# Earlier square roots in a pipelined layer norm, and near attention products in one piece

**Profiler page.** The page is one execution under the profiler, slowest core; times in us unless marked ns, Lnnn a source line. Parts: engine busy times, 40 slices in busy tenths (PEclk is TensorE's granted clock), DMA queues, the critical chain, the costliest instruction groups (busy, mean ns, idle before and its releaser), DMA issues. The chain is left out here.

```text
span 1449.5 us, 23390 instructions
## 1 busy us (share of the span) xinstructions
PE 1060.1 (73%) x7440; PEld 801.9 (55%) x7440; DVE 1135.2 (78%) x2046; ACT 497.7 (34%) x1009; POOL 598.6 (41%) x444
## 2 busy tenths in 40 slices
PE   5646564564505998988579898989988998577776
PEld 4435454343402787887356565656666665355554
DVE  6779996963587787888587888889897989477776
ACT  4357675310043463333223323232323332223332
POOL 0100000007900147777307162534436180877775
PEclk9868888556756999999789999999999999789898
DMA  8136562999334114555456576757675767277765
GB/s 279 60 132 222 194 216 101 293 313 336 106 102 159 31 51 146 172 175 175 156 160 191 181 227 186 218 181 218 201 230 169 239 187 217 73 217 214 215 207 156
DMA packets 244967, 264.72 MB, mean 183 GB/s; under 512 B 22016, under 2 KB 229248, under 8 KB 242816
## 3 DMA queue, kind: packets, MB, share of 16 engines
q1 hardware_dynamic: 195808, 191.27, 42.3%
q10 hardware_dynamic: 36768, 38.54, 7.9%
q0 software_dynamic: 12288, 33.57, 7.3%
HBM read 166.57 MB, written 96.73 MB: 182 GB/s over the span
## 5 line engine op out<-in xcount | busy, mean ns | idle before, releaser
L1677 POOL TENSOR_TENSOR j_acc<-j_acc,j_pr 128x1024 f32<-128x1024 f32 x80 | 191.2, 2390 | 14.2 <-DVEq L1748 2.9
L1104 POOL DMA_INDIRECT slots_in<-g_xr,SIDX x128 | 144.7, 1130 | 70.7 <-issue 68.9
L1568 PEld LDWEIGHTS j_hp<-j_xT,j_wa 128*128 128x128 f32 x1280 | 156.6, 194 | 9.3 <-issue 5.9
L1568 PE MATMUL j_hp<-j_xT,j_wa 128*128 128x128 f32 x1280 | 157.2, 276 | 0.5 <-issue 0.5
L1832 POOL DMA_INDIRECT m_gt<-slots_out,GIDX x128 | 138.6, 1083 | 39.7 <-issue 38.7
L1677 POOL TENSOR_TENSOR j_acc<-j_pr 128x1024 f32<-128x1024 f32 x8 | 18.8, 2350 | 307.7 <-DVEq L1748 307.7
L1593 PE MATMUL j_slot<-V,SH 128*128 128x512 f32 x224 | 117.0, 642 | 23.5 <-DVE j_pr L1740 21.9
L1717 DVE TENSOR_REDUCE j_sc<-j_prod 128x32 f32<-128x1024 f32 x104 | 127.7, 1228 | 3.6
L1593 PE MATMUL j_slot<-K,SH 128*128 128x512 f32 x224 | 110.7, 612 | 17.9 <-PEq L1060 12.0
L1641 ACT COPY j_ob<-j_op 128x512 f32<-128x512 f32 x80 | 46.9, 586 | 193.6 <-PE j_op L1580 193.6
L557 PE MATMUL c_vtp<-ident,c_v 128*128 128x128 f32 x256 | 45.9, 354 | 90.4 <-DVE c_v L484 90.4
(11 more groups left out here) (298 smaller groups left out, 2425.1 us busy)
## 6 DMA issues: line engine op xcount, KB each, us to landing
j_wa<-in_L_ffn_W_dram SPq DMA_DIRECT2D x320, 128.0 KB
slots_in<-zero SPq DMA_DIRECT2D x20, 1024.0 KB, 5.3
j_xs<-slots_in SPq DMA_DIRECT2D x80, 256.0 KB, 3.1
j_wb<-in_L_ffn_W_dram SPq DMA_DIRECT2D x160, 128.0 KB, 2.5
slots_out<-j_ob ACTq DMA_DIRECT2D x80, 256.0 KB, 2.9
v_powers<-c_v SPq DMA_DIRECT2D x16, 1024.0 KB, 4.0
e_table<-padded_taps SPq DMA_DIRECT2D x32, 512.0 KB, 7.2
e_table<-v_powers SPq DMA_DIRECT2D x32, 512.0 KB, 6.2
```

Of the source, the lines that this page charges most:

```text
L1104: pool.indirect_dma_start(xs_dram, bass.IndirectOffsetOnAxis(SIDX[:, j, n:n + 1], 0), xr[j % RING][:], None, bounds_check=SLOTS - 1, oob_i ...
L1568: last = pe.matmul(hp[b][:, i, own], WA[b][:, t, i, d, :], xT[b][:, d, own], start=(d == 0), stop=(d == KD - 1))
L1677: pool.tensor_tensor(dst, first[:], PR[n % NPR][:], ALU.add).then_inc(folded, 1)
```

**Old kernel.**

- time, median of 3 runs: 1454.02 us (1451.19 to 1455.26)
- the profiled execution: 1451.28 us, span 1449.5 us
- TensorE (PE) matmul busy: 1060.1 us, 73%
- VectorE (DVE) busy: 1135.2 us, 78%
- ScalarE (ACT) busy: 497.7 us, 34%
- GpSimd (POOL) busy: 598.6 us, 41%
- first stage: 0 to about 75 us of the span
- attention and experts: about 714 to 1250 us of the span

**Computes.**

```python
def _layernorm(x, axis=-1, eps=1e-05):
    m = jnp.mean(x, axis=axis, keepdims=True)
    v = jnp.var(x, axis=axis, keepdims=True)
    return (x - m) / jnp.sqrt(v + eps)
...
x = L0_attn_x                                   # (1, 4096, 256), float32
xn = _layernorm(x, axis=-1)
s = _L0_attn_ref(xn, ...)
g = _silu(_L0_ffn_ref(xn, ...))
...
# _ripple, 8 heads of 32 features
offsets = jnp.concatenate([jnp.zeros((1,), jnp.int32), (2 ** jnp.arange(n_pow)).astype(jnp.int32)])
pos = jnp.arange(s, dtype=jnp.int32)[:, None] - offsets[None, :]
valid = pos >= 0
posc = jnp.clip(pos, 0)
kg = kh[:, :, posc]
vg = vh[:, :, posc]
sc = jnp.einsum('bhsd,bhskd->bhsk', qh, kg) / np.sqrt(d)
sc = jnp.where(valid[None, None], sc, -jnp.inf)
w = jax.nn.softmax(sc, axis=-1)
tele = jnp.einsum('bhsk,bhskd->bhsd', w, vg)
```

**Patch.** ScalarE takes the square roots of quarters 1 to 3 four blocks earlier in its order. In the attention, ScalarE keeps the half shift in a tile of 48 rows, `lead`, and copies the 32 rows of K (or V) of the head behind it, so that each near offset reads 32 rows in one piece.

```diff
+    AHEAD = 4
...
-                        if (c + 2) % QC == 0:
-                            deviation((c + 2) // QC)
+                        if c + 2 + AHEAD < NC and (c + 2 + AHEAD) % QC == 0:
+                            deviation((c + 2 + AHEAD) // QC)
...
-        wrap = [k.sb(f"j_wrap{i}", [P, HALF, DH]) for i in range(2)]
+        lead = [k.sb(f"j_lead{i}", [P, HALF + NJ, DH]) for i in range(2)]
...
-                    act.copy(wrap[which][:], slot[n % NSLOT][:]).then_inc(wrapped, 1)
+                    act.copy(lead[which][:, 0:HALF, :], slot[n % NSLOT][:]).then_inc(wrapped, 1)
+                    act.copy(lead[which][:, HALF:HALF + NJ, :], (K, V)[which][:, h, :, :]).then_inc(led, 1)
...
-                    if o == 0:
-                        return [(slice(0, NJ), a[:, h, :, :])]
-                    return [(slice(0, o), wrap[which][:, HALF - o:HALF, :]), (slice(o, NJ), a[:, h, 0:NJ - o, :])]
+                    return a[:, h, :, :] if o == 0 else lead[which][:, HALF - o:HALF - o + NJ, :]
...
                             if o == 1:
                                 ve.wait_ge(wrapped, 2 * h + 1)
-                            for js, ks in back(K, h, 0, o):
-                                link(ve.tensor_tensor(prod[:, js, :], q[:, js, :], ks, ALU.mult))
+                                ve.wait_ge(led, 2 * h + 1)
+                            link(ve.tensor_tensor(prod[:], q, back(K, h, 0, o), ALU.mult))
...
                             if o == 1:
                                 ve.wait_ge(wrapped, 2 * h + 2)
-                            for js, src in back(V, h, 1, o):
-                                link(ve.tensor_tensor(dst[:, js, :], src, w[:, js, :], ALU.mult))
+                                ve.wait_ge(led, 2 * h + 2)
+                            link(ve.tensor_tensor(dst[:], back(V, h, 1, o), w, ALU.mult))
```

More of the change, by code:

```diff
@@ L1494, in stage_experts_and_attention @@
         stored = [k.sem(f"j_stored{b}") for b in range(2)]
-        vl = k.sem("j_vl")
+        vl, led = k.sem("j_vl"), k.sem("j_led")
         moved, taken, wrapped = (k.sem(f"j_{n}") for n in ("moved", "taken", "wrapped"))
```

**Effect.** The edit saved 1.1% of the run time.

The changed kernel takes 1437.02 us (median of 6 runs, 1430.87 to 1438.08) against 1452.61 us for the kernel before (6 runs); the ratio is 0.9892, with a 95% interval of 0.9864 to 0.992. That is 15.6 us less. The profiled execution has a span of 1434.9 us.

What follows compares the result with a forecast made beforehand. VectorE was taken to set the first stage's end and to have next to no idle time while making scores. From 1454 us, 5 us for the square roots and 10 us for the attention came off: 1439 us, range 1430 to 1448.

Steps and rivals of the forecast that it cites:

- The square roots: forecast 5 us: First stage: square roots four blocks earlier, 4.9 us, and less TensorE idle time at borders; 5 us, all on the path.
- four blocks of 1.22 us: First stage, ScalarE's block order: eight blocks take 9.73 us, 1.22 us each, so four blocks earlier is 4.9 us earlier.
- the border between quarters: First stage: the borders should also lose a little idle time on TensorE, within the 5 us counted.
- the last quarter's wait: First stage: VectorE stands 5.50 us for the square roots before it normalises the last quarter.
- The size of a whole product: Attention: a whole near product takes 1.21 us, a pair 1.41 us with its gap; 0.20 us saved each.
- The attention: forecast 10 us: Attention: whole near products save VectorE 16 us over 5 offsets, 2 operands and 8 heads; 10 us counted in all.
- the 3 us for the values: Attention, weighted values: VectorE stands for TensorE's shifts, up to 2.90 us at once, so 3 of 8 us count.
- The term for the scores: Attention, scores: most of 8 us should count, 1 us taken off for TensorE's fixed order and over 90% load.
- One premise: Attention: while it makes scores, VectorE has next to no idle time.
- The way to slower that did not come: Attention: 40 whole score products take 1.71 us, losing 0.3 us each; ScalarE's copies add 10 us; 1468 us, slower 0.03.
- ScalarE's copies: Attention: 16 extra copies, about 1.1 us each, fall on an engine a third busy; no cost in the sum.

**Why the prediction was right.**

**The main cause.** Two separate gains reach the end. The first stage, whose square roots come earlier, ends 5.9 us earlier (four kernels with the earlier square roots began the second stage at 69.0 us on average, four without at 74.9). The attention, whose near products became one piece, takes 9.6 us less (three traces of kernels that made the near products in pairs average 518.5 us, four with whole score products 508.9). Together 15.5 us; the time fell by 15.6 us, from 1452.61 to 1437.02. In the two traces alone the stretches add up as well: 6.4 us in the first stage and 8.7 us in the attention, less 0.5 us lost between them, are the 14.6 us by which the spans differ. The forecast was 1439 us with 15 us gained. That it came so close is in part luck: one of its terms did not show and others gave more than was counted, and the same kernel measured a second time gained 13.3 us.

**The square roots: forecast 5 us, measured 5.9.** The forecast took four blocks of 1.22 us, by which ScalarE comes to the square roots earlier, as time off the path. VectorE's chain of constants does set the end of the first stage: the shift of the last quarter's square roots, 6.4 us between the two traces, came out as 6.4 us at the start of the next stage. Four blocks, 4.9 us, made up most of it. The rest is the border between quarters, which the forecast named and put next to nothing on: with the square roots taken in time, TensorE stood still for normalised blocks once (10.7 us, at the start) and no longer four times (12.2 us). The forecast looked at the last quarter's wait alone, 5.50 us, of which 3.25 are left. But VectorE had waited for square roots twice before that, 2.11 and 2.64 us, and these waits are gone (0.08 and 0.07 us). All three together fell from 10.25 to 3.40 us, by 6.85; less the 0.48 us by which VectorE's first reciprocal comes later in this trace, these are the 6.4 us.

**The size of a whole product.** It was forecast at 1.21 us for a pair's 1.41; the weighted values' products took 1.220 us on average, the scores' 1.250, three of 1.58 to 1.60 us among 40 included. The Trainium skill ("VectorE: DVE Perf Modes", the section on the TRN2 errata) gives a float32 tensor_tensor add a fixed cost of 151 cycles at 0.96 GHz beside one cycle for each element, so an estimate of 1.224 us for 1024 elements, and says to cut work into few large tiles for that reason. The trace agrees: 0.18 us for 32 elements, 1.19 for 992, 1.22 for 1024.

**The attention: forecast 10 us, measured 9.6, but shared out otherwise.** Whole products save VectorE 0.20 us each; the forecast took 7 us of that from the scores and 3 us from the weighted values. With the scores alone made whole the attention took 510.4 us, and with both 510.7. The step that failed is the 3 us for the values: their stretches (from a softmax to the next head's first score product, seven of them) took 165.5 us on average in four traces with the values as pairs (164.3 to 167.8) and 164.2 in three with whole ones (163.5 to 165.5), 1.3 us less, which the scatter covers. VectorE's busy time in them fell by 4.9 us, and its idle time rose by 3.6: in the wait for TensorE's shifts alone it stood 13.4 to 17.0 us with pairs and 19.4 to 19.7 us with whole products. The term for the scores was about right. With the waits behind GpSimd set aside the attention got 9.8 us shorter (510.7 to 500.8 us on average), and 7.3 of these lie in the eight stretches in which scores are made (306.1 to 298.8 us). The other 2.5 us lie in the softmax and the values' stretches, where single traces of pairs scatter by as much; whose they are stays open. One premise was too strong: while VectorE makes scores it is not next to never idle, but stands some 2 us a head for TensorE's shifts. These waits did not grow, though (17.1 to 18.4 us in all with pairs, 16.5 to 18.7 with whole products), so they took little of the saving.

**A reading that would have misled.** Between the two traces of before and after alone, the scores' part of heads 1 to 7 (from the first score product to the addition of the mask) shrank by only 4.0 us and the values' parts (from the first weighted product to the next head's first score product) by 4.3 us, which looks as if both counted alike. The scores' part also holds the products of Q and K at offset 0, which wait for GpSimd for 4.8 us in one trace of pairs and for 9.5 in another; the trace of before happened to have the short waits. Only further traces of the same work showed that.

**The way to slower that did not come.** The strongest risk in the forecast was that all whole score products take 1.71 us, as the product of Q and K at offset 0 did while GpSimd was adding up (its folds). The mechanism was right: with GpSimd's folds halved, all eight products of Q and K at offset 0 took 1.22 to 1.23 us, and the scores' part of heads 1 to 7 fell by 7.1 us. But the product at offset 0 comes second in a head and waits behind the last folds of the head before, while the products that were made whole come later: in the changed kernel three of 40 took 1.58 to 1.60 us, the others about 1.22. The Trainium skill ("SBUF — State Buffer", Who interferes with whom) has the rule that a VectorE instruction with two SBUF inputs and a GpSimd instruction that reads SBUF exclude each other for a whole instruction, and that one with a single SBUF input, outside the two-port modes, isn't touched. The trace agrees on both: a product of 2.84 us that ends 1.09 us behind a fold, and products of `lead` with weights in PSUM at 1.21 to 1.22 us, all 40 of them, while folds run.

**ScalarE's copies.** They took 1.05 us each, 16 of them. The kernel before with the copies added took 1450.59 us beside 1450.13 us, ratio 1.001 (0.9979 to 1.0041), though VectorE still waited for them: no cost could be measured.

**What stays open.** With one part of the change alone, the square roots or the near products, the times differ from the kernel before by 3.5 and 7.2 us in their medians, with intervals as wide as the differences; that the parts add up is shown by the stretches in the traces and not by those totals. The trace of the kernel before with the copies added has a span of 1435.3 us though its attention is no shorter: behind the last softmax it had 208.5 us left, where the kernel before had 221.5. Of that last stretch the 34.0 us to the first gather are the same in all seven traces with full folds; what follows, which the change does not touch, varies by up to 15 us between traces, about as much as the whole gain. Why was not tried.

**What to carry to other kernels.**

Two neighbouring instructions of the bounding engine that can read one piece are worth one fixed cost, here 0.20 us each time with the gap, and a copy on an engine that is a third busy can make them one piece at no cost that showed. Count that saving only where the engine's waits for others do not grow by it: of 8 us 7.3 came through while scores were made, and of 7 us no more than 1.3, which is inside the scatter, while weighted values waited for TensorE's shifts. When a stage is paced by a fixed order, a scalar-sized step that others wait for belongs as early in that order as its inputs allow. To size the gain, add up the waits for it at every turn (here 10.25 us in three quarters) and not only at the last (5.50), and take off what stays (3.40).

**What was not expected of the hardware.**

A VectorE product of two SBUF operands and a GpSimd add of SBUF operands took turns, one whole instruction at a time: a 1.22 us product took up to 3.31 us, never longer, although folds stood in line behind each other; so it waited for the fold in flight and went ahead of the next, and that one then took 3.16 instead of 2.35 us. In the profile both waits stand within the duration, so the instruction looks slow and not blocked. The sum of these waits varied from 4.8 to 10.1 us between traces with full folds and explains most of the scatter of the attention: without them the three traces with pairs lie within 1.5 us of each other.
